# A decoder layer on one core: loads reordered, norms, copies and one quantisation step moved between engines

## The edit

- The loads are issued in another order and partly from another queue: W_qk moves to SyncE's queue behind the first two tiles of x, tiles 2 and 3 and the ALiBi table to ScalarE's queue, and the index rows behind W_up_T.
- The normalisation itself moves from GpSimd to ScalarE for the second and third layer norm, and from VectorE to ScalarE for the last four tiles of the first. Epsilon is no longer added in a step of its own: the statistics carry a third group that brings it into the variance.
- The fill of v2 for the first half moves from GpSimd to VectorE, ahead of the data; that for the second half goes to GpSimd's start.
- The odd half of the copy of v moves from VectorE to ScalarE, the low part of the ALiBi table from VectorE to GpSimd (over all 128 partitions), the rows of the cross mask from VectorE to GpSimd (without a fill ahead).
- Step 6 of both quantisations, which adds the rounding constant, moves from VectorE to GpSimd. The down weights' separate multiplication by `w_factor` is left out: it goes into the scales as ScalarE copies them.
- Of the first half's key slots one moves from ScalarE to GpSimd. Durations assumed by the scheduler are renewed, its weights are drawn anew and now have a term that grows with the tile, so the order of stages changes on every engine.

```diff
-QUANT_STEPS = {UP: 10, DOWN: 11}
+QUANT_STEPS = {UP: 10, DOWN: 10}
+POOL_STEP = 6
...
-K_ENGINE = {(0, 0): ("act", "act", "dve", "dve"), (0, 1): ("act", "pool", "dve", "dve"),
+K_ENGINE = {(0, 0): ("act", "pool", "dve", "dve"), (0, 1): ("act", "pool", "dve", "dve"),
...
+def norm_by_act(n, t):
+    return n != LN1 or t >= HALF
...
-            add("quant", (m, s), "dve", us, before)
+            add("quant", (m, s), "pool" if s == POOL_STEP else "dve", 4.0 if s == POOL_STEP else us, before)
...
-        way[name, at] += urgency.get(name, 0.0)
+        line = line_of(name, at)
+        way[name, at] += urgency.get(line, 0.0) + urgency.get(line + "+", 0.0) * (at[-1] if at else 0)
...
         def _(sp):
-            for t in range(HALF):
+            for t in range(2):
                 sp.dma_start(x_sb[:, t, :], x_tiles[t]).then_inc(x_loaded[t], 16)
-            sp.dma_start(alibi_sb[:, :], alibi).then_inc(alibi_loaded, 16)
+            sp.dma_start(w_T[:, WQ:WK + 1, :, :], W_qk_T.rearrange("m (i p) o -> p m i o", p=P)).then_inc(qk_loaded, 16)
             sp.dma_start(x_sb[:, HALF:TILES, :], x_tiles[HALF:TILES].rearrange("t p e -> p t e")).then_inc(
                 x_loaded[HALF], 16)
-            sp.dma_start(bit_rows[:, :], bits).then_inc(bits_loaded, 16)
...
+            sp.dma_start(bit_rows[:, :], bits).then_inc(bits_loaded, 16)
...
         def _(pool):
...
                 if stage == "rstd":
                     n, t = at
                     pool.wait_ge(var_ready[n], t + 1)
-                    pool.tensor_scalar(var_eps[:, n, t:t + 1], mean_var[:, n, t, 1:2], LN_EPS, None,
-                                       ALU.add).then_inc(pool_step, 1)
-                    steps += 1
-                    pool.wait_ge(pool_step, steps)
-                    pool.tensor_tensor(rstd[:, n, t:t + 1], var_eps[:, n, t:t + 1], minus_half[:, :],
+                    pool.tensor_tensor(rstd[:, n, t:t + 1], mean_var[:, n, t, 1:2], minus_half[:, :],
                                        ALU.pow).then_inc(rstd_ready[n], 1)
...
-                    pool.tensor_scalar(xn[:, ring[t % len(ring)], :], x_sb[:, t, :], rstd[:, n, t:t + 1],
-                                       shift[:, n, t:t + 1], ALU.mult, ALU.add).then_inc(xn_ready[n], 1)
...
+                if stage == "bias_lo":
+                    pool.wait_ge(s_bias_hi, 1)
+                    pool.tensor_tensor(s_bias[:, :], alibi_sb[:, :], s_hi[:, :].bitcast(F32),
+                                       ALU.subtract).then_inc(s_bias_lo, 1)
+                if stage == "x_rows":
...
+                        pool.tensor_scalar(x_mask[:, :, b * S:(b + 1) * S], mask_u8[:, :, :], mask_line[:, 2 * b:2 * b + 1],
+                                           mask_line[:, 2 * b + 1:2 * b + 2], ALU.mult, ALU.add).then_inc(x_mask_ready, 1)
+                if stage == "quant" and at[1] == POOL_STEP:
+                    m, s = at
+                    pool.wait_ge(quant_step, quants(m - 1) + s if m else s)
+                    pool.tensor_tensor(q_x[:, :], q_x[:, :], q_big[:, :], ALU.add).then_inc(quant_step, 1)
...
         def _(act):
             act.dma_start(const[:, :], consts).then_inc(const_loaded, 16)
+            for t in range(2, HALF):
+                act.dma_start(x_sb[:, t, :], x_tiles[t]).then_inc(x_loaded[t], 16)
             act.dma_start(bias_cols[:, :], biases).then_inc(bias_cols_loaded, 16)
-            act.dma_start(w_T[:, WQ:WK + 1, :, :], W_qk_T.rearrange("m (i p) o -> p m i o", p=P)).then_inc(qk_loaded, 16)
             act.dma_start(w_T[:, WV:WO + 1, :, :], W_vo_T.rearrange("m (i p) o -> p m i o", p=P)).then_inc(vo_loaded, 16)
+            act.dma_start(alibi_sb[:, :], alibi).then_inc(alibi_loaded, 16)
...
+                if stage == "norm" and norm_by_act(*at):
+                    n, t = at
+                    ring = XN_RING[n]
+                    act.wait_ge(shift_ready[n], t + 1 - (HALF if n == LN1 else 0))
+                    if t >= len(ring):
+                        act.wait_ge(xn_turned[n], t - len(ring) + 1)
+                    act.activation(xn[:, ring[t % len(ring)], :], x_sb[:, t, :], ACT.Identity,
+                                   bias=shift[:, n, t:t + 1], scale=rstd[:, n, t:t + 1]).then_inc(
+                                       xn_late_ready if n == LN1 else xn_ready[n], 1)
...
+                if stage == "v_odd":
...
+                    act.activation(v2[S:P, first:first + 4, :, 1, 0:D], bank[v_bank(h, pair)][S:P, :].rearrange(
+                        "p (b g d) -> p b g d", b=4, d=D), ACT.Copy).then_inc(v_odd_ready, 1)
...
+                        act.wait_ge(h_factor_ready, 1)
+                        act.activation(spread, bank[7][:, :], ACT.Copy, scale=w_factor[:, :]).then_inc(scale_ready, 1)
...
         def quantise(m, s):
...
-                if s == 6:
-                    return dve.tensor_tensor(q_x[:, :], q_x[:, :], q_big[:, :], ALU.add)
...
-                if s == 9:
-                    dve.wait_ge(h_factor_ready, 1)
-                    return dve.tensor_scalar(q_code[:, :], q_x[:, :], w_factor[:, :], None, ALU.mult)
...
+                if stage == "eps_fill":
+                    for first, value in ((6, 0.0), (7, 0.0), (8, E * LN_EPS)):
+                        dve.memset(stats[:, :, :, first:first + 1], value).then_inc(eps_set, 1)
+                    dve.wait_ge(eps_set, 3)
+                if stage == "v2_zero" and at[0] == 0:
+                    dve.memset(v2[:, 0:B // 2, :, :, :], 0.0).then_inc(v2_zeroed[0], 1)
...
-                    step(dve.bn_stats(stats[:, n, t, :], x_sb[:, t, :]))
+                    step(dve.bn_stats(stats[:, n, t, 0:6], x_sb[:, t, :]))
                     dve.bn_aggr(mean_var[:, n, t, :], stats[:, n, t, :]).then_inc(var_ready[n], 1)
```

More of the change, by code:

```diff
@@ L104, in layer_norm @@
         ring = XN_RING[n]
-        add("stats", (n, t), "dve", 0.64, before)
-        add("rstd", (n, t), "pool", 0.86 if n == LN1 else 1.15, [("stats", (n, t))])
+        add("stats", (n, t), "dve", 0.64, before + [("eps_fill", ())])
+        add("rstd", (n, t), "pool", 0.98 if norm_by_act(n, t) else 0.60, [("stats", (n, t))] + ([("v2_zero", (1,))] if n == LN1 else []))
         reused = [("turn", (n, t - len(ring)))] if t >= len(ring) else []
-        if n == LN1:
+        if not norm_by_act(n, t):
             add("norm", (n, t), "dve", 0.42, [("rstd", (n, t))] + reused)
         else:
-            add("norm", (n, t), "pool", 0.55, [("rstd", (n, t))] + reused)
+            add("norm", (n, t), "act", 0.39, [("rstd", (n, t))] + reused)
         last = ("low", (t,)) if n == LN3 else ("turn_copy", (n, t))
@@ L119, in stages @@
         add(name, at, f"dma {name} {at}", us)
-    add("warm_fill", (), "pool", 0.4)
+    add("warm_fill", (), "pool", 0.53)
+    add("eps_fill", (), "dve", 0.3)
     for i in range(WARM):
@@ L151, in stages @@
             add("v_even", at, "act", 0.62, [("v", at), ("v2_zero", (h,))])
[L152 to L155, removed]
+            add("v_odd", at, "act", 0.62, [("v", at), ("v2_zero", (h,))])
+    add("v2_zero", (0,), "dve", 1.7, [("eps_fill", ())])
+    add("v2_zero", (1,), "pool", 2.4, [("warm_fill", ())])
+    add("q_bias", (), "dve", 0.15, [("load_biases", ())])
     for t in range(TILES):
@@ L263 @@
 URGENCY = {
[L264 to L273, removed]
@@ L274 @@
-    "x_prob_copy": 0.6, "x_read": -24.8, "x_scores": -15.6, "x_table": 19.9,
-}
-def schedule(hop=0.07, patience=0.1, urgency=URGENCY, timed=False, noise=None):
+    "add_bo": 23.5, "add_bo+": 2.6, "add_down": 10.6, "add_down+": 0.27, "amax": 16.6, "amax+": 1.35,
+    "attn_copy": 32.3, "attn_copy+": 2.19, "attn_turn": 34.9, "attn_turn+": -4.7, "bias_hi": 45.2,
+    "bias_lo": -14.2, "binade": 5.2, "bo_fold": -7.4, "bo_sum": 9.0, "down": 0.7, "down+": -4.18,
+    "eps_fill": 2.5, "exp": -32.1, "exp+": -1.42, "final": 40.5, "final+": 3.3, "gelu": 28.7, "gelu+": 1.96,
@@ L281, in schedule, with line_of @@
+    "x_rows": 14.8, "x_scores": 5.6, "x_scores+": 1.87, "x_valid": -15.9,
+}
+def line_of(name, at):
+    return f"{name}{at[0]}" if name in ("stats", "rstd", "norm", "turn", "turn_copy", "quant", "v2_zero") else name
+def schedule(hop=0.07, patience=0.06, urgency=URGENCY, timed=False, noise=None):
     table = stages()
@@ L455, in decoder_layer @@
         half_set = sem("half_set")
-        v2_zeroed = sem("v2_zeroed")
-        v2_ones_set = sem("v2_ones_set")
-        x_mask_filled = sem("x_mask_filled")
+        eps_set = sem("eps_set")
+        v2_zeroed = [sem(f"v2_zeroed{h}") for h in range(2)]
+        v2_ones_set = [sem(f"v2_ones_set{h}") for h in range(2)]
         x_mask_ready = sem("x_mask_ready")
@@ L467, in decoder_layer @@
         rstd_ready = [sem(f"rstd_ready{i}") for i in range(3)]
+        shift_ready = [sem(f"shift_ready{i}") for i in range(3)]
         xn_ready = [sem(f"xn_ready{i}") for i in range(3)]
+        xn_late_ready = sem("xn_late_ready")
         xn_turned = [sem(f"xn_turned{i}") for i in range(3)]
```

(45 more changed lines are left out.)

122 lines of the change are left out of this document (65 added, 57 removed), and 4 rows, old and new, of the table URGENCY.

## The program it belongs to

```python
x = x + attn(layernorm(x), Wq, bq, Wk, bk, Wv, bv, Wo, bo)       # 16 heads of 16, causal, ALiBi
x = x + cross_attn(layernorm(x), ctx, mask)                      # one head of 256, masked softmax
x = x + ffn(layernorm(x), up_kernel, up_bias, down_kernel, down_bias)

def quantize_to_mxfp4(w, block_size=32):      # both weights of the ffn, at run time
    wb = w.reshape(K // block_size, block_size, N)
    amax = jnp.max(jnp.abs(wb), axis=1, keepdims=True)
    scales = jnp.exp2(jnp.floor(jnp.log2(jnp.maximum(amax, 1e-30))) - 2.0)
    x = wb / scales
    q = jnp.sign(x) * FP4_GRID[jnp.digitize(jnp.abs(x), FP4_MIDS)]
    return q, scales

def ffn(inputs, ...):                         # 256 -> 1024 -> 256
    h = gelu(inputs @ (q_up * s_up) + up_bias)
    return h @ (q_dn * s_dn) + down_bias
```

## Baseline

| what | value |
|---|---|
| time, median of 2 runs | 143.13 us (142.55 to 143.72) |
| the profiled execution's own time | 141.88 us |
| its span in the trace | 139.9 us |
| TensorE (PE) busy | 117.4 us, 84% |
| VectorE (DVE) busy | 105.7 us, 76% |
| GpSimd (POOL) busy | 76.3 us, 55% |
| ScalarE (ACT) busy | 75.9 us, 54% |
| moved by DMA | 10.92 MB |

### One profiled run, no edit

How to read it: one execution, slowest core, us unless ns; L and a number is a source line. 1 busy time by engine, 2 the same in 40 slices (tenths; PEclk the granted TensorE clock), 3 DMA queues, 4 the chain that set the end, 5 groups by cost and what they waited for, 6 DMA issues and landing times. The chain is left out here.

```text
span 139.9 us, 3117 instructions
## 1 busy us (share of the span) xinstructions
PE 117.4 (84%) x1038; PEld 82.0 (59%) x1043; DVE 105.7 (76%) x241; ACT 75.9 (54%) x154; POOL 76.3 (55%) x132
## 2 busy tenths in 40 slices
PE   0044999999999997999999899979881787999991
PEld 0023844864467666756677767846441376788870
DVE  0578285989956599888998999977995878398752
ACT  2233137622788683567566637624993747855530
POOL 8785240208892034081767408787888008786750
PEclk9999999999999999999999999999999999999999
DMA  4899999710081000000000000000000000004022
GB/s 124 259 371 375 405 330 301 259 48 2 0 256 51 2 0 5 0 0 5 0 0 5 0 2 5 0 0 5 0 0 0 0 2 0 5 0 150 7 75 75
DMA packets 8911, 10.92 MB, mean 78 GB/s; under 512 B 1600, under 2 KB 7872, under 8 KB 8768
## 3 DMA queue, kind: packets, MB, share of 16 engines
q1 hardware_dynamic: 7552, 9.54, 19.8%
q10 hardware_dynamic: 1344, 1.19, 2.9%
HBM read 9.68 MB, written 1.05 MB: 77 GB/s over the span
## 5 line engine op out<-in xcount | busy, mean ns | idle before, releaser
L583 POOL TENSOR_SCALAR var_eps<-mean_var 128x1 f32<-128x1 f32 x24 | 9.4, 390 | 36.9 <-DVE mean_var L842 36.2
L1007 PE MATMUL bank<-const,xn 128*128 128x128 f32 x48 | 10.5, 308 | 15.2 <-DVE xn L850 9.4
L973 DVE SCALAR_TENSOR_TENSOR h_lo<-h_sb,h_factor,h_hi 128x256 f16<-128x256 f32 (+1 forms) x24 | 14.7, 617 | 6.0 <-POOL h_hi L641 4.4
L1171 PE MATMUL bank<-xn_T,w_T 128*128 128x256 f16 (+1 forms) x96 | 17.6, 308 | 1.1 <-ACT h_sb L756 1.0
L1007 PEld LDWEIGHTS bank<-const,xn 128*128 128x128 f32 x48 | 5.8, 151 | 20.0 <-issue 19.4
L756 ACT ACTIVATE h_sb<-bank,bias_cols 128x256 f32<-128x256 f32 (+1 forms) x24 | 12.9, 544 | 6.4 <-PE bank L1171 5.9
L587 POOL TENSOR_TENSOR rstd<-var_eps,minus_half 128x1 f32<-128x1 f32 x24 | 14.7, 613 | 2.0
L1188 PE MATMUL bank<-w_down_q,h_hi 128*128 128x256 bf16 x64 | 14.9, 273 | 0.2 <-DVE h_lo L973 0.2
L1188 PE MATMUL bank<-w_down_q,h_lo 128*128 128x256 bf16 x64 | 14.9, 272 | 0.0
L1029 PE MATMUL bank<-xn_T,w_T 128*128 128x512 f32 x32 | 14.8, 605 | 0.0
L841 DVE BATCH_NORM_STATS2 stats<-x_sb 128x6 f32<-128x256 f32 x24 | 10.1, 419 | 5.2 <-DMA x_sb<-in_x_dram 5.1
(11 more groups left out here) (100 smaller groups left out, 265.4 us busy)
## 6 DMA issues: line engine op xcount, KB each, us to landing
raw_T<-in_W_up_T_dram SPq DMA_DIRECT2D x1, 1024.0 KB, 11.1
raw<-in_W_up_dram SPq DMA_DIRECT2D x1, 1024.0 KB, 13.4
ctx_T<-in_ctx_by_feature_dram SPq DMA_DIRECT2D x1, 1024.0 KB, 9.6
ctx_sb<-in_ctx_dram SPq DMA_DIRECT2D x1, 1024.0 KB, 10.0
raw_T<-in_W_down_T_dram SPq DMA_DIRECT2D x1, 1024.0 KB, 6.0
raw<-in_W_down_dram SPq DMA_DIRECT2D x1, 1024.0 KB, 5.4
out_dram<-x_sb SPq DMA_DIRECT2D x8, 128.0 KB, 1.8
x_sb<-in_x_dram SPq DMA_DIRECT2D x4, 128.0 KB, 3.6
```

The lines of the kernel that those rows point to most:

```text
L973: dve.scalar_tensor_tensor(out=h_lo[:, i % H_RING, 0:n], in0=h_sb[:, i % H_RING, 0:n], scalar=h_factor[:, :], in1=h_hi[:, i % H_RING, 0:n] ...
L1007: last = pe.transpose(dst[:, c * P:(c + 1) * P], xn[:, ring[t % len(ring)], c * P:(c + 1) * P], ident)
L1171: last = pe.matmul(dst[:, 0:block_columns(i)], w_up_q[:, c, f * P:(f + 1) * P], xn_T16[:, tiles[0]:tiles[-1] + 1, at16:at16 + P], start=(k ...
```

## Measured

New time over old: 0.9625, so faster.

The changed kernel takes 137.79 us in the median of 11 runs (136.74 to 139.33), the kernel before 143.17 on the same chip (142.1 to 145.18, 10 runs). The ratio is 0.9625, with an interval of 0.9568 to 0.9681. The same two kernels on another chip gave 137.84 us (6 runs) against 142.58, a ratio of 0.9687 (0.9634 to 0.974). The ratios leave disturbed runs out, the medians hold them all. So the kernel became 4.7 to 5.4 us faster.

A forecast was written before the change was run, and what follows sets the result against it. The prediction took TensorE to set the end, idle mainly at the start and the turn from attention to feed-forward. 143.1 - 2.3 - 2.7 = 138.1 us; it predicted 138.0 us, range 134.5 to 142.0.

The forecast's parts named there:

- the start: Kernel start: projections begin at 10.5 to 10.8 us instead of 12.95, through reordered loads and first memset on VectorE; worth 2.3 us.
- the turn: From attention to feed-forward: last tiles' two layer norms shorten by 0.74 us each and GpSimd is relieved; 2.7 us in all.
- the rounding addition on GpSimd: Both quantisations: 4.0 us on GpSimd against 1.21 on VectorE, chain 2.8 us longer, counted as nothing since attention runs meanwhile.
- 1.5 for the last tile: At the turn: the last tile passes two norms, each 0.74 us shorter without the epsilon step and with ScalarE normalising.
- 1.2 more for GpSimd's queue: At the turn: GpSimd gives back 21.2 us of queued work, counted within the 2.7 us in all.
- The strongest way to end slower: GpSimd's addition delays queued norms and stretches VectorE instructions, down weights come late: about 146 us; slower had chance 0.09.

## Review

### Why the prediction came close, and where its steps were wrong

The prediction was 138.0 us, from 143.1 less 2.3 at the start and less 2.7 at the turn. The time is 137.8. The total came out by luck, because two misses cancel: the start gave nothing, and the turn gave more than was counted, by a way that was not seen.

**The main cause of the gain** is the new order of stages and the moves between engines together, above all the norms on ScalarE; neither brings it alone. All moves in the old order took 142.45 us, the time of before (142.66), and without the rounding addition on GpSimd 140.79 against 142.15. The changed kernel with only the second and third norms and the step for epsilon back on GpSimd took 145.2 against 142.66. Both together take 137.8.

What the order does shows in the traces. The down weights are ready at about 100 us instead of 113, the first `down` matmul moves from 113.9 to 103.6 us, and `down` matmuls fill TensorE while the last tiles are still in attention. TensorE's idle time between 90 and 120 us falls from 6.93 to 2.33, and 1.57 us of that is paid between 80 and 90. The new order also puts the rounding addition where it holds no VectorE instruction, while in the old order it holds one for 4.44 us.

How much of the gain the early weights carry stays open. With the weights held back to 114.4 us the changed kernel took 145.78, slower than before, but holding them back also changed the order of other stages. On one chip, with the addition on VectorE in both, the old order with weights at 111.1 us took 140.79 and the new one with weights at 101.1 took 140.1: 0.7 us, with intervals that overlap.

**The start was to gain 2.3 us: this step failed.** The projections were to begin at 10.5 to 10.8 us instead of 12.95, since W_qk comes earlier and the fourth norm no longer runs beside a memset. They begin at 12.34 us in the trace shown here and at 13.22 in the first one, with v and still on W_vo, and by 20 us TensorE has done 0.43 us less work, without the matmuls that only keep it warm. In the nine traces of kernels with the changed loads they begin at 12.23 to 13.38 us, in the two with the loads of before at 12.95 and 11.94. The prediction had read that they wait for W_vo, and W_qk no longer stands ahead of it in its queue. But two tiles of x now do, W_vo is issued at 2.66 us instead of 2.12, and it lands 9.5 to 10.5 us after its issue in the nine traces, against 10.8 and 9.8 in the two. The DMA engines are busy for 0.92 of the first 20 us before and 0.93 after. The timeline of the start of the changed kernel also shows a new wait on VectorE:

```profile
5.28 0.41 DVE L915 TENSOR_SCALAR xn<-x_sb,mean_var,rstd 128x256 f32<-128x256 f32 x1 [0.22 <-POOL rstd L620]
...
8.91 0.17 DVE L893 TENSOR_SCALAR bq_scaled<-bias_cols 128x2 f32<-128x2 f32 x1 [2.66 <-DMA bias_cols<-in_biases_dram]
8.99 0.41 DVE L915 TENSOR_SCALAR xn<-x_sb,mean_var,rstd 128x256 f32<-128x256 f32 x1
...
12.34 1.97 PE L1096 MATMUL bank<-w_T,xn_T 128*64 128x128 f32 x16
```

The scaling of the q bias stands ahead of the second norm in VectorE's order, and it waits 2.66 us for a load of 7 KB. The change put two tiles of x ahead of that load in ScalarE's queue. The list of loads (queue, size, us from issue to landing):

```profile
w_T<-in_W_vo_T_dram ACTq DMA_DIRECT2D x1, 512.0 KB, 9.6
...
bias_cols<-in_biases_dram ACTq DMA_DIRECT2D x1, 7.0 KB, 6.8
```

It was issued at 1.15 us and landed after 3.0 us in the kernel before; here it was issued at 2.12 and took 6.8. W_vo, issued behind it, took 9.6 us, and the first projection starts as it lands, so it is W_vo and not the wait for the bias that sets this start. The Trainium skill, page "DMA: Bandwidth & Descriptors", section "Queues, rings and completion order", says that within one queue each DMA engine consumes descriptors in ring order; the trace agrees, in that the 7 KB load landed behind the two tiles (4.9 us). The prediction looked at what the reordering brings forward and not at what it pushes back. That was read from the traces; no run tested the start alone. But in the old order the norms alone gave a ratio of 0.9885, and all moves and loads except the rounding addition 0.9869, on another chip, so the loads and the other moves together added nothing that these runs can tell.

**The turn was to gain 2.7 us from shorter norms: right in its mechanism, too high in its size, and blind to the larger part.** The 2.7 us were 1.5 for the last tile and 1.2 more for GpSimd's queue, for which no working was given. With the norms moved alone the kernel took 141.06 us against 142.66, so they bring 1.6 us. The terms of one norm in the changed kernel (line, engine, operation, shapes, count; busy us and mean ns of one; idle time before and what ended it):

```profile
L703 ACT ACTIVATE xn<-x_sb,shift,rstd 128x256 f32<-128x256 f32 x20 | 12.0, 598 | 5.2 <-POOL shift L624 5.2
```

```profile
L620 POOL TENSOR_TENSOR rstd<-mean_var,minus_half 128x1 f32<-128x1 f32 x24 | 17.0, 711 | 32.7 <-DVE mean_var L907 32.6
...
L624 POOL TENSOR_SCALAR shift<-mean_var,rstd 128x1 f32<-128x1 f32 x20 | 6.8, 340 | 2.0
```

On ScalarE the norm takes 598 ns, not the 390 taken from copies of that size. The copies that it was likened to (382 to 385 ns here) read PSUM and have no operand for each partition; the norm reads SBUF and has two, a scale and a bias. The gelu of the same size reads PSUM with one such operand and takes 476, so the operands seem to make most of the difference. The chain of epsilon, root, shift and norm was 390 + 613 + 413 + 738 = 2154 ns and is 711 + 340 + 598 = 1649, so 0.5 us are saved per norm and not 0.74. Not seen at all was the larger part, what the newly drawn order does with the moves: by the traces the down weights' chain finishes about 12 us earlier, which gives TensorE work that waits for no norm. The prediction took the order as given and counted only lengths of stages.

**The rounding addition on GpSimd was to cost nothing: nearly right for the new order, wrong as a rule.** Its length was estimated at 4.0 us and is 4.06. The estimate does not say how it comes from 724 ns for 256 elements to 4.0 us for 2048, which are eight times as many (5.8 us); 4.0 is also the duration that the change's scheduler assumes. In the new order it gains about 1.1 us (137.84 with it, 138.9 with it back on VectorE, with intervals that overlap). In the old order it costs about 1.3% (a ratio of 0.9998 with it, 0.9869 without, on two chips); there it held a VectorE instruction for 4.44 us instead of 0.75.

**The strongest way to end slower, about 146 us, was not idle.** It needed GpSimd's addition to hold up the norms and the down weights to come late. With the norms back on GpSimd the kernel took 145.2 us, and with the weights held back 145.78. In the first, though, TensorE's longest wait for a norm ended at 92.46 us, before the addition began at 95.48, so it was not the addition that held up that norm. The change has neither: the norms left GpSimd, and the weights come early.

### What to carry to other kernels

Where an engine that sets the end sits idle between the pieces of a dependent chain, ask which work could fill the hole and what holds that work back; here, by the traces, it was a weight quantisation that finished some 12 us later than it had to. A move between engines and the order of the work must be judged together: the moves alone were worth 0 to 1.3%, both together 3 to 4%, and the new order without the norms' move was no better than the old. A trace that shows a hole filled does not yet show what the filling is worth: a run that changes the order in one place and keeps the rest is needed for that. When loads change places, look up each small load that is pushed back and what stands behind its first user in that engine's order.

### What the runs showed of the hardware

GpSimd's addition of two SBUF tiles of 128x2048 in bf16 takes 4.06 us, and a VectorE instruction with two SBUF inputs that starts beside it is held until it ends: 4.44 and 4.34 us instead of 0.75 in two kernels. In the second of them, where such an instruction was already running when the addition began, the addition itself took 4.49 us. VectorE's residuals with one input in PSUM and its statistics, which have one input, run beside it in their usual 0.42 to 0.49 us. That does not hold for every instruction with one tile as input: in the kernel before a VectorE norm of 128x256 took 1.84 us beside a memset on GpSimd, and about 0.40 otherwise. The Trainium skill, page "SBUF — State Buffer", section "SBUF: two separate sides", says that a port pair shared by the two engines is an exclusive lock, which a VectorE instruction with two SBUF inputs takes against a GpSimd one that reads SBUF, and that the other blocks for the whole instruction; the trace agrees, with 4.44 us that end 0.54 us behind the addition.

In some kernels in which TensorE had little to do at the turn, its granted clock fell. In the one with the down weights held back it was 0.90 in the stretch with 4.53 us of work in 10 and a wait of 3.26 us, and 0.76 in the next, so TensorE spent part of it at 1.2 GHz instead of 2.4; in the changed kernel it stays at 1.00 there. In the kernel with all moves in the old order it was 0.83 between 110 and 120 us, behind a stretch with 6.91 us of work, and of 64 weight loads for `down` most took 98 ns and the longest 151. The profiled execution of before kept 1.00, though it has 6.68 us of work between 100 and 110 and a wait of 3.24 us. But its clock differs from execution to execution: on the second chip its executions at a mean clock of 1.0 took 141.41 to 142.3 us, and the two at 0.973 took 144.14 and 145.38, while the changed kernel's six had 0.995 to 1.0. That may be why the medians differ by more (4.7 to 5.4 us) than the two traces (3.6); it was not tested.
